# Split copies of the next pair's queries and keys, an earlier block of x, four maxima moved, and the bias added ahead in the last chunk

## The chip, the cores and the metric

One Trainium2 chip (trn2), eight cores. Each core computes one sequence of the batch of eight, with the same program and no traffic between cores. The metric is the device time of the slowest core, in microseconds (us). TensorE is PE in the rows, VectorE DVE, ScalarE ACT, GpSimd POOL, SyncE SP.

## The reference

Per sequence x is 2048 tokens by 1024.

```
c_q = x @ W_DQ;  c_kv = x @ W_DKV                      # latents, 256 wide
Q = [c_q @ W_UQ, rope(c_q @ W_QR)]                     # 16 heads of 64 + 32
K = [c_kv @ W_UK, rope(x @ W_KR) for all heads];  V = c_kv @ W_UV
w = softmax(causal(clip(Q K^T, -80, 80)) / sqrt(96))
x = layernorm(x + (w @ V) @ W_O)
# W' = fake_quant(W): scale = max|W| / 127, round, clip, times scale
h = gelu(x @ W_fc'^T + b_fc + 2 (x A_fc^T) B_fc^T)     # 4096 wide
y = h @ W_proj'^T + b_proj + 2 (h A_proj^T) B_proj^T
out = layernorm(x + y)
```

## The kernel before

The program is written engine by engine; each engine has its own queue in program order, and all order between engines is by counting semaphores (`then_inc`, `wait_ge`). Activations lie transposed, features on partitions and tokens along the free dimension.

**First projections.** x comes in four blocks of 512 tokens. A list `groups` holds the order of the groups of matmuls; group k writes PSUM bank (k + 4) mod 8 and waits until group k - 8 has been evicted. Stage A of a block is kv, kv, q, q, kr (the latents and the shared rotary key, 8 matmuls each); stage B is four times qr, qs, v, v (rotary queries, their swapped twin, values; 2 matmuls each), and for pair 0 also pq and pk (its queries and keys). The order is A0 A1 B0 A2 B1 A3 B2 B3. ScalarE evicts kv, q, v and pq; VectorE does kr, qr, qs and pk: L1049 and L1051 multiply by the rotation's tables RC and RDm, L1053 adds, L1056 and L1057 copy pair 0's keys. The loads of this stage are casting DMAs on GpSimd's queue (L521 to L535): wDKV, block 0 of x in four quarters, wDQ, wKR, the two tables, block 1 of x, wQR, wUV, block 2 and so on.

**Attention.** The 16 heads go as 8 pairs, each with NU = 36 units; a unit is one or two key tiles of 128 by up to 512 queries for both heads. For unit g TensorE makes scores (L623) into one of two PSUM slots PSD, ScalarE takes the exponential (L905) into PT, VectorE clips and masks it (L1142, L1146), and TensorE multiplies with V and with ones (L657, L663) five units later (`LAG`). Within pair c, behind the units 5, 12, 18 and 29 (`NEXT_AT`), there is a "next" item: TensorE produces queries and keys of pair c + 1 for one block of tokens (L635: four matmuls of queries into the slot's first bank, four of keys into its second, one semaphore step at the end), ScalarE copies head 0's half (L913) and VectorE head 1's (L1127). Item j + 2 reuses the slot of item j. There are 28 such items, 7 pairs by 4. They are numbered here in order of time.

Between the units VectorE takes the largest absolute value of the weights wFC and wPR (`absmax`, L1061, 64 pieces of 128x1024, through a ring of four buffers STG that GpSimd's queue fills, the first four pieces behind the loads of the projections), one behind each unit with g % 4 == 1 up to g = 253. The scales come from two reductions at g = 132 and 254. From g = 160 on VectorE also rounds the first pieces (L996, L1004).

**Output projection, layer norm, feed-forward.** 32 groups of output projection; the feed-forward runs over eight chunks of 256 tokens (`NTC`), up (L789), GELU on ScalarE (L961), down (L814) with the adapter last (L819). For each of the eight blocks dc of 128 features of a chunk, ScalarE evicts with scale and bias to PTMP (L970), VectorE adds it to y in XA (L1263) and ScalarE squares the sum (L977). In the first and last chunk TensorE sums each block (L753, L756) for the statistics; in the others VectorE gathers. Meanwhile VectorE centres and divides the chunk before (L1214, L1222). Behind the last block come L987, L1289, L950, L952, L1295, L1301 and the stores.

Of the kernel before, what the change touches and what calls it, by code (L numbers as in the profile page):

```python
# [26 lines left out]
TC = 256  # L27
# [90 lines left out]
def build():  # L118
# [202 lines left out]
    s_pr = sem("s_pr")  # L321
    s_pa = sem("s_pa")
    s_y2 = sem("s_y2")
    s_sq2 = sem("s_sq2")
# [16 lines left out]
    groups = []  # L341
    for stage, nb in (("A", 0), ("A", 1), ("B", 0), ("A", 2), ("B", 1), ("A", 3), ("B", 2), ("B", 3)):
        if stage == "A":
            groups += [("kv", nb, 0), ("kv", nb, 1), ("q", nb, 0), ("q", nb, 1), ("kr", nb, 0)]
            continue
        for g in range(4):
            groups += [("qr", nb, g), ("qs", nb, g), ("v", nb, 2 * g), ("v", nb, 2 * g + 1)]
            if g == 0 and nb >= 2:
                groups += [("pq", nb, 0), ("pk", nb, 0)]
        if nb == 1:  # L350
            groups += [("pq", 0, 0), ("pk", 0, 0), ("pq", 1, 0), ("pk", 1, 0)]
# [104 lines left out]
    def y2(t, dc):  # L456
        return xa(dc, TC * t, TC)
# [59 lines left out]
    def pool(e):  # L517
        def load(dst, src, done):
            e.dma_start(dst, src).then_inc(done, 16)

        load(WDKV[:, :], wDKV[:, :], d_w["dkv"])  # L521
        for i in range(4):
            load(XA[:, 1024 * i:1024 * i + 1024], xP[:, 1024 * i:1024 * i + 1024], d_x0[i])
        load(WDQ[:, :], wDQ[:, :], d_w["dq"])
        load(WKR[:, :], wKR[:, :], d_w["kr"])
        load(RC[0:32, :], ropeC[:, :], d_w["rc"])
        load(RDm[0:32, :], ropeD[:, :], d_w["rd"])
        load(XA[:, 4096:8192], xP[:, 4096:8192], d_x1[0])
        load(WQR[:, :], wQR[:, :], d_w["qr"])
# [40 lines left out]
    def pe(e):  # L570
# [59 lines left out]
        def produce(c, nb, slot):  # L630
            for k, (w, x) in enumerate(((WUQ, CQ), (WUK, CKV))):
                for l in range(2):
                    for i in range(2):
                        o = D * l + 128 * c + 64 * i
                        mm = e.matmul(PSD[slot][64 * i:64 * i + 64, 512 * k:512 * k + 512],  # L635
                                      w[:, o:o + 64],
                                      x[:, 2048 * l + 512 * nb:2048 * l + 512 * nb + 512],
                                      start=(l == 0), stop=(l == 1))
            mm.then_inc(s_prd, 1)

# [162 lines left out]
        def down(t, dc):  # L803
            n = 8 * t + dc
            if t == 0:
                e.wait_ge(s_q2, 32 + 4 * dc + 4)
            if dc >= 3:
                e.wait_ge(s_pa, n - 2)
            elif t == 1:
                e.wait_ge(s_pa, 8)  # L810
# [44 lines left out]
    def act(e):  # L855
# [43 lines left out]
        for j, (kind, a, nb) in enumerate(ITEMS):  # L899
# [11 lines left out]
            elif kind == "next":  # L911
                e.wait_ge(s_prd, 4 * a + nb - 3)
                e.copy(qk_of(a % 2, 0, nb), PSD[j % 2][0:64, 0:1024].rearrange(  # L913
                    "p (k t) -> p k t", k=2)).then_inc(s_qcp, 1)
        logarithm(4 * NPAIR - 1)
# [39 lines left out]
        for t in range(NTC):  # L955
# [9 lines left out]
            for dc in range(8):  # L965
                n = 8 * t + dc
                e.wait_ge(s_pr, n + 1)
                if n >= 2:
                    e.wait_ge(s_y2, n - 1)
                e.activation(PTMP[n % 2][:, 0:TC], dnb(t, dc),  # L970
                             AF.Identity, bias=BPRS[:, dc:dc + 1],
                             scale=SML[:, 5:6]).then_inc(s_pa, 1)
                e.wait_ge(s_y2, n + 1)
# [17 lines left out]
    def dve(e):  # L991
# [33 lines left out]
        for q in range(1, 4):  # L1025
            e.tensor_copy(RDm[32 * q:32 * q + 32, :], RDm[0:32, :]).then_inc(s_tab, 1)
        e.wait_ge(s_tab, 6)
        keys = queries = 0
        for k, (kind, nb, m) in enumerate(groups):
            bank = BK[(k + 4) % 8]  # L1030
            tok = slice(512 * nb, 512 * nb + 512)
            if kind in ON_DVE or kind == "pk":
                e.wait_ge(s_mm0, k + 1)
# [21 lines left out]
            elif kind == "pk":  # L1055
                e.tensor_copy(KH[0][0][0:64, tok], bank[0:64, 0:512])  # L1056
                e.tensor_copy(KH[0][1][64:128, tok], bank[64:128, 0:512]).then_inc(s_kcp, 1)  # L1057

        def absmax(ci):
            e.wait_ge(d_ax[ci % 4], 16 * (ci // 4 + 1))  # L1060
            e.tensor_reduce(MXW[:, ci:ci + 1], STG[:, 1024 * (ci % 4):1024 * (ci % 4) + 1024],  # L1061
                            AXX, ALU.max, apply_absolute_value=True).then_inc(s_ax, 1)

# [57 lines left out]
        for j, (kind, g, _) in enumerate(ITEMS):  # L1121

            if j + 1 < len(ITEMS):
                then, c, nb = ITEMS[j + 1]
                if then == "next":
                    e.wait_ge(s_prd, 4 * c + nb - 3)
                    e.tensor_copy(qk_of(c % 2, 1, nb), PSD[(j + 1) % 2][64:128, 0:1024].rearrange(  # L1127
                        "p (k t) -> p k t", k=2)).then_inc(s_kcp, 1)
                elif then == "scale":
# [15 lines left out]
            if ext > lo:  # L1145
                e.tensor_scalar(heads2(pt, lo, ext), heads2(pt, lo, ext), HI, LO, ALU.min,  # L1146
                                ALU.max).then_inc(s_clip, 1)
            if g % 4 == 1 and g < 256:
                absmax(g // 4)
            if g + 8 in SCALE_AT:  # L1150
# [93 lines left out]
        for t in range(NTC):  # L1244
# [9 lines left out]
            for dc in range(8):  # L1254
                n = 8 * t + dc
                if t == 0:
                    while kq <= quant_upto(dc):
                        quant_step(kq)
                        kq += 1
                e.wait_ge(s_pa, n + 1)  # L1260
                if t and dc == 0:
                    e.wait_ge(s_stm, STM[t])
                e.tensor_add(y2(t, dc), PTMP[n % 2][:, 0:TC], y2(t, dc)).then_inc(s_y2, 1)  # L1263
                if t:
# [127 lines left out]
```

## Time and profile before

| | |
|---|---|
| median of 3 runs | 1024.65 us (1024.17 to 1024.74) |
| profiled execution | 1025.31 us |
| its slowest core (core 5), first to last instruction | 1023.8 us (the others 1021.7 to 1022.9) |
| PE, PE weight load, DVE, ACT busy | 939.6, 636.9, 574.7, 622.9 us |
| first projections | until 91.4 us |
| attention with "next" items | 91.4 to about 400 us |
| granted clock, mean | 0.993 |

The profile is of one execution. Each row of a timeline has the start in us, the length in us, the engine, the line of the kernel, the operation, what it writes and reads, and how many follow one another; in brackets stands the idle time before it and who ended it. Matmuls are pipelined, so the next of the same shape starts before one has ended.

### The profile page before, as it was taken

To read this page: it belongs to the slowest core of one execution; us is meant where nothing else is said; L and a number is where in the kernel's file an instruction comes from. 1 tells how busy PE (TensorE), PEld (TensorE's weight loads), DVE (VectorE), ACT (ScalarE), POOL (GpSimd) and SP (SyncE) were. 2 spreads that over 40 slices of the span, in tenths; PEclk is the share of its full clock that TensorE was granted. 3 is DMA by queue.
4 is the path that set the end of the run, shared out by engine and by line. 5 is a ranking of instruction groups with operands and counts; after the bars stand their busy time and mean duration, and the time that the engine had idled before them with its cause. 6 is when DMAs were issued, how large, how long until landed. Compare 5 with 4: busy or idle time off the path is not lost.

```text
span 1023.8 us, 23204 instructions; the slowest of 8 cores (1021.7 to 1023.8 us)
## 1 busy us (share of the span) xinstructions
PE 939.6 (92%) x8172; PEld 636.9 (62%) x8172; DVE 574.7 (56%) x1161; ACT 622.9 (61%) x944; POOL 64.6 (6%) x113
## 2 busy tenths in 40 slices
PE   4898888898888878999999999999999999999995
PEld 1343444444444444444477888888888887888884
DVE  4459787878889898768998304224051331503213
ACT  1347999999999999978652252443524444253452
POOL 4000111111112111200000000000000000000000
PEclk9999999999999999999999999999999999999998
DMA  9932343443666644995458100000000000100002
GB/s 131 165 96 63 111 128 106 116 131 105 186 175 178 212 152 142 300 242 183 137 160 263 35 1 27 17 15 29 2 33 11 23 21 7 37 2 28 17 12 72
DMA packets 35583, 99.03 MB, mean 97 GB/s; under 512 B 4688, under 2 KB 13136, under 8 KB 35088
## 3 DMA queue, kind: packets, MB, share of 16 engines
q0 software_dynamic: 15504, 52.96, 20.2%
q1 hardware_dynamic: 19968, 44.60, 13.9%
q8 instruction: 69, 1.13, 0.5%
q14 instruction: 42, 0.34, 0.1%
HBM read 97.54 MB, written 8.39 MB: 103 GB/s over the span
## 4 chain that ended last, share of the span: by engine, by line
PE 61%; ACT 14%; DVE 10%; issue 9%; DMA 4%; POOL 0%; ACTq 0%; DVEq 0%; SPq 0%; POOLq 0%
PE PSD L814 17%; PE PSD L789 10%; ACT PT L905 8%; PE PSD L623 7%; PE PS L789 5%; PE BIG L789 5%; DVE QK L1127 3%; DMA XA<-xP 2%; PE PSD L587 2%; PE PSD L635 2%; ACT HH L961 2%; PE PS L814 2%; ACT RD L865 1%; PE PS L657 1%; PE PS L663 1%
## 5 line engine op out<-in xcount | busy, mean ns | idle before, releaser
L905 ACT ACTIVATE PT<-PSD 128x1024 bf16<-128x1024 f32 (+1 forms) x288 | 272.9, 979 | 15.6 <-PE PSD L623 11.2
L814 PE MATMUL PSD<-HH,RTP 128*128 128x256 bf16 x1856 | 214.1, 273 | 2.6 <-ACT HH L961 2.6
L623 PE MATMUL PSD<-QK 96*64 96x512 bf16 (+7 forms) x1280 | 173.4, 351 | 33.4 <-ACT PT L905 16.5
L814 PEld LDWEIGHTS PSD<-HH,RTP 128*128 128x128 bf16 x1856 | 180.3, 98 | 30.5 <-issue 9.7
L623 PEld LDWEIGHTS PSD<-QK 96*64 96x64 bf16 (+1 forms) x1280 | 61.7, 108 | 121.0 <-issue 112.0
L789 PE MATMUL PSD<-XA,RTF 128*128 128x256 bf16 x1104 | 126.2, 273 | 0.4 <-ACT HH L961 0.4
L1146 DVE TENSOR_SCALAR PT<-PT 128x1024 bf16<-128x1024 bf16 (+3 forms) x288 | 107.0, 378 | 31.9 <-ACT PT L905 29.7
L789 PEld LDWEIGHTS PSD<-XA,RTF 128*128 128x128 bf16 x1104 | 106.5, 98 | 15.5 <-issue 2.1
L1252 DVE TENSOR_SCALAR UPt<-PSD,SML 128x256 bf16<-128x256 f32 x8 | 3.9, 483 | 196.6 <-PE PSD L835 196.6
L1263 DVE TENSOR_TENSOR XA<-PTMP,XA 128x256 bf16<-128x256 f32 x64 | 27.2, 425 | 118.6 <-ACT PTMP L970 118.6
L970 ACT ACTIVATE PTMP<-PSD,BPRS,SML 128x256 f32<-128x256 f32 x58 | 32.6, 563 | 99.5 <-PE PSD L819 99.5
L961 ACT ACTIVATE HH<-PSD,BFCS,SML 128x256 bf16<-128x256 f32 x138 | 65.7, 573 | 43.6 <-PE PSD L800 39.7
L1061 DVE TENSOR_REDUCE MXW<-STG 128x1 f32<-128x1024 f32 x64 | 77.5, 1211 | 0.0
L657 PE MATMUL BIG<-PT,VP 128*64 128x512 bf16 (+3 forms) x384 | 70.0, 351 | 5.8 <-DVE XA L1067 5.6
L663 PE MATMUL BIG<-PT,ONES 128*64 128x512 bf16 (+3 forms) x384 | 70.1, 351 | 0.0
L734 PE MATMUL PSD<-XA,WOB 128*128 128x512 bf16 x256 | 60.1, 379 | 0.0
L789 PE MATMUL PS<-XA,RTF 128*128 128x256 bf16 x496 | 59.9, 273 | 0.0
L961 ACT ACTIVATE HH<-PS,BFCS,SML 128x256 bf16<-128x256 f32 x62 | 32.1, 569 | 45.2 <-PE BIG L800 43.3
L1142 DVE SCALAR_TENSOR_TENSOR PT<-PT,TRI 128x256 bf16<-128x256 bf16 (+1 forms) x96 | 48.8, 508 | 8.4 <-ACT PT L905 7.9
L789 PE MATMUL BIG<-XA,RTF 128*128 128x256 bf16 x448 | 53.5, 273 | 0.0
L789 PEld LDWEIGHTS PS<-XA,RTF 128*128 128x128 bf16 x496 | 47.2, 98 | 8.4 <-issue 3.0
L789 PEld LDWEIGHTS BIG<-XA,RTF 128*128 128x128 bf16 x448 | 43.8, 98 | 5.1
(211 smaller groups left out, 1212.9 us busy)
## 6 DMA issues: line engine op xcount, KB each, us to landing
STG<-wFCr POOLq DMA_DIRECT2D x32, 512.0 KB, 3.8
STG<-wPRr POOLq DMA_DIRECT2D x32, 512.0 KB, 4.1
QX<-wFCr SPq DMA_DIRECT2D x20, 512.0 KB, 5.8
STG<-wPRr SPq DMA_DIRECT2D x20, 512.0 KB, 5.3
XR<-xP POOLq DMA_DIRECT2D x16, 512.0 KB, 7.0
out<-OST SPq DMA_DIRECT2D x56, 128.0 KB, 1.9
STG<-wFCr SPq DMA_DIRECT2D x12, 512.0 KB, 8.0
XR<-wPRr SPq DMA_DIRECT2D x10, 512.0 KB, 6.4
```

The lines of the kernel that those rows point to most:

```text
L623: mm = e.matmul(PSD[slot][64 * hf:64 * hf + 64, 512 * i + at:512 * i + at + ext], KH[c % 2][i][0:rows, 128 * kt + 64 * hf:128 * kt + 64 * ...
L657: e.matmul(OB[n % 2][64 * i:64 * i + 64, lq:lq + ext], VP[:, o:o + 64], PTB[g % NPT][:, 512 * i + at:512 * i + at + ext], start=first, sto ...
L663: mm = e.matmul(DB[n % 2][64 * i:64 * i + 64, lq:lq + ext], ONES[:, :], PTB[g % NPT][:, 512 * i + at:512 * i + at + ext], start=first, sto ...
L734: mm = e.matmul(BK[s % 4][:, 0:512], WOB[:, 1024 * ds + 128 * hc:1024 * ds + 128 * hc + 128], xa(hc, 512 * nb, 512), start=(hc == 0), stop ...
L789: e.matmul(upb(t, oc), RTF[:, 1024 * oc + 128 * i:1024 * oc + 128 * i + 128], xa(i, TC * t, TC), start=(i == 0 and not (t and oc % 8 >= 4) ...
L814: e.matmul(dnb(t, dc), RTP[dc][:, 128 * f:128 * f + 128], HH[:, TC * f:TC * f + TC], start=(f == 0), stop=False)
L905: e.activation(heads2(PTB[a % NPT], 0, ext), heads2(PSD[j % 2], 0, ext), AF.Exp, scale=ISQ).then_inc(s_exp, 1)
L961: e.activation(HH[:, TC * oc:TC * oc + TC], upb(t, oc), AF.Gelu, bias=BFCS[:, oc:oc + 1], scale=SML[:, 2:3]).then_inc(s_gelu, 1)
L970: e.activation(PTMP[n % 2][:, 0:TC], dnb(t, dc), AF.Identity, bias=BPRS[:, dc:dc + 1], scale=SML[:, 5:6]).then_inc(s_pa, 1)
L1061: e.tensor_reduce(MXW[:, ci:ci + 1], STG[:, 1024 * (ci % 4):1024 * (ci % 4) + 1024], AXX, ALU.max, apply_absolute_value=True).then_inc(s_a ...
L1142: e.scalar_tensor_tensor(heads2(pt, 0, lo), heads2(pt, 0, lo), LO, TRI[:, 0:2 * lo].rearrange("p (h x) -> p h x", h=2), ALU.max, ALU.min). ...
L1146: e.tensor_scalar(heads2(pt, lo, ext), heads2(pt, lo, ext), HI, LO, ALU.min, ALU.max).then_inc(s_clip, 1)
```

## The change

Four edits.

1. In a "next" item the semaphore steps behind the four query matmuls and again behind the four key matmuls; each of the two copying engines copies the queries and then the keys, in two instructions of 64x512 instead of one of 64x1024.
2. `groups` starts with kv of block 0 and kv of block 1, then q and kr of block 0, q and kr of block 1; the load of block 1 of x stands ahead of wDQ, wKR and the two tables. The rest of both orders is as it was.
3. Four of the 64 maxima come in the first projections, ahead of the qr groups 0 and 2 of blocks 2 and 3 on VectorE. The others follow at the same units as before, four pieces further on, up to g = 237.
4. In the last chunk ScalarE adds the bias to y ahead of the matmuls' end, and VectorE multiplies the PSUM result by the scale and adds that sum, in one instruction that reads PSUM. TensorE's reuse of the bank then waits for VectorE.

```diff
@@ -320,6 +320,7 @@
     s_pa = sem("s_pa")
+    s_yb = sem("s_yb")
     s_y2 = sem("s_y2")
@@ -339,7 +340,11 @@
     groups = []
-    for stage, nb in (("A", 0), ("A", 1), ("B", 0), ("A", 2), ("B", 1), ("A", 3), ("B", 2), ("B", 3)):
+    for j in range(2):
+        groups += [("kv", j, 0), ("kv", j, 1)]
+    for j in range(2):
+        groups += [("q", j, 0), ("q", j, 1), ("kr", j, 0)]
+    for stage, nb in (("B", 0), ("A", 2), ("B", 1), ("A", 3), ("B", 2), ("B", 3)):
         if stage == "A":
@@ -521,11 +526,11 @@
             load(XA[:, 1024 * i:1024 * i + 1024], xP[:, 1024 * i:1024 * i + 1024], d_x0[i])
+        load(XA[:, 4096:8192], xP[:, 4096:8192], d_x1[0])
         load(WDQ[:, :], wDQ[:, :], d_w["dq"])
...
         load(RDm[0:32, :], ropeD[:, :], d_w["rd"])
-        load(XA[:, 4096:8192], xP[:, 4096:8192], d_x1[0])
         load(WQR[:, :], wQR[:, :], d_w["qr"])
@@ -636,7 +641,7 @@
                                       start=(l == 0), stop=(l == 1))
-            mm.then_inc(s_prd, 1)
+                mm.then_inc(s_prd, 1)
 
@@ -804,7 +809,9 @@
                 e.wait_ge(s_q2, 32 + 4 * dc + 4)
-            if dc >= 3:
+            if dc >= 3 and t == NTC - 1:
+                e.wait_ge(s_y2, n - 2)
+            elif dc >= 3:
                 e.wait_ge(s_pa, n - 2)
@@ -909,9 +916,11 @@
             elif kind == "next":
-                e.wait_ge(s_prd, 4 * a + nb - 3)
-                e.copy(qk_of(a % 2, 0, nb), PSD[j % 2][0:64, 0:1024].rearrange(
-                    "p (k t) -> p k t", k=2)).then_inc(s_qcp, 1)
+                to = qk_of(a % 2, 0, nb)
+                e.wait_ge(s_prd, 8 * a + 2 * nb - 7)
+                e.copy(to[:, 0, :], PSD[j % 2][0:64, 0:512])
+                e.wait_ge(s_prd, 8 * a + 2 * nb - 6)
+                e.copy(to[:, 1, :], PSD[j % 2][0:64, 512:1024]).then_inc(s_qcp, 1)
         logarithm(4 * NPAIR - 1)
@@ -964,12 +973,17 @@
                 n = 8 * t + dc
-                e.wait_ge(s_pr, n + 1)
                 if n >= 2:
                     e.wait_ge(s_y2, n - 1)
-                e.activation(PTMP[n % 2][:, 0:TC], dnb(t, dc),
-                             AF.Identity, bias=BPRS[:, dc:dc + 1],
-                             scale=SML[:, 5:6]).then_inc(s_pa, 1)
+                if t == NTC - 1:
+                    e.activation(PTMP[n % 2][:, 0:TC], y2(t, dc), AF.Identity,
+                                 bias=BPRS[:, dc:dc + 1]).then_inc(s_yb, 1)
+                else:
+                    e.wait_ge(s_pr, n + 1)
+                    e.activation(PTMP[n % 2][:, 0:TC], dnb(t, dc),
+                                 AF.Identity, bias=BPRS[:, dc:dc + 1],
+                                 scale=SML[:, 5:6]).then_inc(s_pa, 1)
                 e.wait_ge(s_y2, n + 1)
@@ -1025,10 +1039,20 @@
         e.wait_ge(s_tab, 6)
+        def absmax(ci):
+            e.wait_ge(d_ax[ci % 4], 16 * (ci // 4 + 1))
+            e.tensor_reduce(MXW[:, ci:ci + 1], STG[:, 1024 * (ci % 4):1024 * (ci % 4) + 1024],
+                            AXX, ALU.max, apply_absolute_value=True).then_inc(s_ax, 1)
         keys = queries = 0
...
             tok = slice(512 * nb, 512 * nb + 512)
+            if (kind, m) == ("qr", 0) and nb >= 2:
+                absmax(2 * nb - 4)
+            if (kind, m) == ("qr", 2) and nb >= 2:
+                absmax(2 * nb - 3)
             if kind in ON_DVE or kind == "pk":
@@ -1056,11 +1080,6 @@
 
-        def absmax(ci):
-            e.wait_ge(d_ax[ci % 4], 16 * (ci // 4 + 1))
-            e.tensor_reduce(MXW[:, ci:ci + 1], STG[:, 1024 * (ci % 4):1024 * (ci % 4) + 1024],
-                            AXX, ALU.max, apply_absolute_value=True).then_inc(s_ax, 1)
         def normalise(n):
@@ -1123,9 +1142,11 @@
                 if then == "next":
-                    e.wait_ge(s_prd, 4 * c + nb - 3)
-                    e.tensor_copy(qk_of(c % 2, 1, nb), PSD[(j + 1) % 2][64:128, 0:1024].rearrange(
-                        "p (k t) -> p k t", k=2)).then_inc(s_kcp, 1)
+                    to = qk_of(c % 2, 1, nb)
+                    e.wait_ge(s_prd, 8 * c + 2 * nb - 7)
+                    e.tensor_copy(to[:, 0, :], PSD[(j + 1) % 2][64:128, 0:512])
+                    e.wait_ge(s_prd, 8 * c + 2 * nb - 6)
+                    e.tensor_copy(to[:, 1, :], PSD[(j + 1) % 2][64:128, 512:1024]).then_inc(s_kcp, 1)
                 elif then == "scale":
@@ -1145,8 +1166,8 @@
                                 ALU.max).then_inc(s_clip, 1)
-            if g % 4 == 1 and g < 256:
-                absmax(g // 4)
+            if g % 4 == 1 and g < 240:
+                absmax(g // 4 + 4)
             if g + 8 in SCALE_AT:
@@ -1257,10 +1278,19 @@
                         kq += 1
-                e.wait_ge(s_pa, n + 1)
+                if t == NTC - 1:
+                    e.wait_ge(s_yb, dc + 1)
+                    e.wait_ge(s_pr, n + 1)
+                else:
+                    e.wait_ge(s_pa, n + 1)
                 if t and dc == 0:
                     e.wait_ge(s_stm, STM[t])
-                e.tensor_add(y2(t, dc), PTMP[n % 2][:, 0:TC], y2(t, dc)).then_inc(s_y2, 1)
+                if t == NTC - 1:
+                    e.scalar_tensor_tensor(y2(t, dc), dnb(t, dc), SML[:, 5:6],
+                                           PTMP[n % 2][:, 0:TC], ALU.mult, ALU.add
+                                           ).then_inc(s_y2, 1)
+                else:
+                    e.tensor_add(y2(t, dc), PTMP[n % 2][:, 0:TC], y2(t, dc)).then_inc(s_y2, 1)
                 if t:
...
```

## Rows read from the trace of the kernel before

**Rows 1.** The spans of the cores: core, span in us, mean granted clock.

```profile
core 5: 1023.8 us, clock 0.993
```

**Rows 2.** Busy us by engine in two stretches; then granted clock, DMA share, GB/s.

```profile
39.70:91.40 51.70, 51.13 (x225) 20.12 (x224) 35.85 (x61) 25.97 (x48) 0.00 (x0) 1.00 0.48 106
91.40:405.30 313.90, 268.90 (x2510) 139.85 (x2512) 266.74 (x504) 292.95 (x345) 43.13 (x71) 1.00 0.48 140
```

**Rows 3.** Timeline of TensorE: start, us, line, count, idle before and its releaser.

```profile
91.49 0.95 PE L623 MATMUL PSD<-QK 96*64 96x512 bf16 x8 [0.26 <-DVE RT L1051]
```

**Rows 4.** Timeline around the fourth "next" item, all engines, weight loads left out.

```profile
127.44 0.62 PE L635 MATMUL PSD<-CQ,WUQ 128*64 128x512 bf16 x4 [0.29 <-ACT PT L905]
...
127.86 0.62 PE L635 MATMUL PSD<-CKV,WUK 128*64 128x512 bf16 x4
...
128.58 1.01 ACT L913 CAST QK<-PSD 64x1024 bf16<-64x1024 f32 x1 [0.26 <-PE PSD L635]
128.60 1.23 DVE L1127 CAST QK<-PSD 64x1024 bf16<-64x1024 f32 x1 [0.77 <-PE PSD L635]
...
129.97 0.62 PE L623 MATMUL PSD<-QK 96*64 96x512 bf16 x4 [0.18 <-DVE QK L1127]
...
130.75 1.02 ACT L905 ACTIVATE PT<-PSD 128x1024 bf16<-128x1024 f32 x1 [0.21 <-PE PSD L623]
```

**Rows 5.** Timeline of VectorE at the copies of pair 0's keys.

```profile
65.53 0.68 DVE L1056 CAST QK<-PS 64x512 bf16<-64x512 f32 x1
66.22 0.69 DVE L1057 CAST QK<-PS 64x512 bf16<-64x512 f32 x1
```

**Rows 6.** Timeline of VectorE at the end of the first projections.

```profile
82.53 0.43 DVE L1053 TENSOR_TENSOR QRt<-RT,RT 128x512 bf16<-128x512 bf16 x1
83.06 0.69 DVE L1049 TENSOR_TENSOR RT<-PSD,RC 128x512 bf16<-128x512 f32 x1
83.67 0.68 DVE L1051 TENSOR_TENSOR RT<-PSD,RDm 128x512 bf16<-128x512 f32 x1
```

**Rows 7.** Timeline of ScalarE at two value evictions.

```profile
41.23 1.07 ACT L892 CAST VP<-PSD 128x512 bf16<-128x512 f32 x2 [2.66 <-PE PSD L613]
```

**Rows 8.** Line L1127, 28 copies: us and times that VectorE sat idle before it.

```profile
  PE PSD L635: 11.1, 17
```

**Rows 9.** Line L913, 28 copies: us and times that others waited for it.

```profile
  PE PSD L623: 1.6, 3
```

**Rows 10.** Timeline of the start, all engines.

```profile
5.82 0.57 POOL L519 DMA_DIRECT2D RDm<-ropeD  x1
...
16.88 3.40 PE L587 MATMUL PS<-XA,WDKV 128*128 128x512 bf16 x10 [0.60 <-DMA XA<-xP]
...
21.23 2.12 DVE L1023 COPY RC<-RC 32x2048 bf16<-32x2048 bf16 x3 [11.13 <-DMA RC<-ropeC]
...
29.14 5.30 PE L587 MATMUL PSD<-XA,WDKV 128*128 128x512 bf16 x16 [3.57 <-DMA XA<-xP]
```

**Rows 11.** DMA issues by tile, KB each, us from issue to landing.

```profile
RDm<-ropeD POOLq DMA_DIRECT2D x1, 128.0 KB, 16.1
```

**Rows 12.** Timeline of TensorE on core 7, block 1's first groups.

```profile
29.11 3.61 PE L587 MATMUL PSD<-XA,WDKV 128*128 128x512 bf16 x16 [2.72 <-DMA XA<-xP]
```

**Rows 13.** Busy us by engine in a stretch behind 29.14; the clock is the 0.50.

```profile
31.00:32.00 1.00, 1.00 (x4) 0.39 (x3) 0.00 (x0) 0.00 (x0) 0.00 (x0) 0.50 1.02 180
```

**Rows 14.** Timeline of VectorE late in attention, a maximum and what follows it.

```profile
383.44 1.21 DVE L1061 TENSOR_REDUCE MXW<-STG 128x1 f32<-128x1024 f32 x1
384.57 0.90 DVE L1146 TENSOR_SCALAR PT<-PT 128x1024 bf16<-128x1024 bf16 x2
```

**Rows 15.** Timeline of the tail of the last chunk, all engines.

```profile
1011.94 0.56 ACT L970 ACTIVATE PTMP<-PSD,BPRS,SML 128x256 f32<-128x256 f32 x1 [2.16 <-PE PSD L819]
1012.61 0.43 DVE L1263 TENSOR_TENSOR XA<-PTMP,XA 128x256 bf16<-128x256 f32 x1 [2.73 <-ACT PTMP L970]
...
1014.67 0.42 DVE L1289 SCALAR_TENSOR_TENSOR RS<-BIG,RS 128x256 f32<-128x256 f32 x1 [0.64 <-ACT RS L987]
```

## The prediction

> **What bounds the kernel now.** I read the spans of the cores first [rows 1]. The profiled execution took 1025.31 us, its slowest core's span is 1023.8, so 1.5 us lie outside it, and the execution was 0.66 us above the median of the runs, 1024.65. The sum below is a difference in the span of that core and is carried over to the median.
>
> Then the busy time by stretch [rows 2]. In the first projections, up to 91.4 us, TensorE is busy 51.1 of 51.7 us, so it looks like the bound. In attention, 91.4 to 405.3, ScalarE is busy 293 of 314 us, TensorE only 269. From the output projection on, TensorE is the bound to the end of the last chunk. The reader should see that ScalarE's 21 idle us in attention are all that edit 1 below can win, and that they lie almost wholly at the 28 "next" items.
>
> The timeline corrects the first reading. The first scores matmul of attention, at 91.49, was released by VectorE's multiply L1051 [rows 3], not by TensorE's own queue. TensorE had only 0.26 us of idle there, so both are near the bound, but VectorE is last: from 76 us on it runs without a gap. An instruction added to it there is paid for; one taken away would be worth at most 0.26.
>
> **Edit 1, queries and keys copied apart (28 places).** In the shown place [rows 4] the query matmuls begin at 127.44 and the key matmuls at 127.86. Both engines' copies begin 0.72 to 0.74 after the latter (128.58, 128.60). VectorE's ends at 129.83, the scores that reuse this PSUM slot start at 129.97, and the exponential behind them at 130.75, 0.21 late. The path is: products, VectorE's copy, scores, exponential.
> After the change VectorE can take the queries at 127.44 + 0.74 = 128.18 and the keys behind them. One 64x512 copy takes 0.69 [rows 5]. The trace has no two such copies from the same partitions one behind the other, so the step between them is bounded: 0.69, as between L1056 and L1057, which change from partitions 0-63 to 64-127 and do not overlap; or 0.61, as from L1049 (0.69 long) to L1051, which stay on the same partitions and overlap by 0.08 [rows 5, 6]. The new pair stays on its partitions, so I take 0.61. Then it ends at 128.18 + 0.61 + 0.69 = 129.48 instead of 129.83: 0.35 sooner (0.27 with 0.69). The rest of the path follows: TensorE is through with its attend matmuls by about 129.6, ScalarE with the exponential before by about 130.4, so the late exponential can come 0.35 sooner. ScalarE itself pays two copies of 0.59 that overlap by 0.11, 1.07 for 1.01 [rows 7, 4], which its 0.26 of waiting here hides.
> VectorE came to its copy early, and waited for the products, 17 times of 28; in 3 of these the scores wait for ScalarE's copy instead [rows 8, 9]. So 14 places gain: 14 x 0.35 = 4.9. In the other 11 VectorE is late (a maximum or a rounding lies ahead of the copy) and the pair costs 0.61 + 0.69 against 1.23: +0.06 each, 0.7; the 3 on ScalarE cost 0.06 each, 0.2. Net -4.0; at the first of the 14 VectorE has only 0.21 of slack, so I take -3.9. With no overlap on either engine: 14 x 0.27 = 3.8, less 11 x 0.15 and 3 x 0.17: net -1.6. The two ends are -1.6 and -3.9.
> The Trainium skill, VectorE: DVE Perf Modes, section The DRAIN you can't avoid, says that the next VectorE operation does not start until the pipe is empty, whatever the semaphores; by it a split copy always pays a second whole instruction and edit 1 is worth the lower end. The step of 0.61 behind an instruction of 0.69 in rows 6 does not agree.
>
> **Edit 2, second block of x ahead of four weights.** Today the last quarter of block 0 starts its matmuls at 16.88; RDm, the last of the four loads, has landed at 5.82 + 16.1 = 21.9; block 1 is waited for until 29.14 [rows 10, 11]. The four take 21.9 - 16.9 = 5.0 us of the queue, so block 1 comes at about 24.1. But TensorE does not wait during those 5 us now: it does block 0's query latents and rotary keys, from 20.28 (16.88 + 3.40) to 25.57 (29.14 - 3.57), 5.3 us. After the change these come behind block 1's kv groups. So TensorE idles 20.3 to 24.1, and has 5.3 us more left to do when it starts 5.0 us sooner: +0.3. WDQ is 512 of the four loads' 896 KB and would be there by 27, when its groups are due at 27.5 or later; the tables of the rotation land at 29, their copies (2.12 us for one table, RC) end by 33.3, about when block 0's rotary keys come; WQR is where it was in the queue. Nothing else is late.
> The clock: on this core block 1's first sixteen matmuls took 5.30 us instead of the 3.61 of core 7, at a granted clock of 0.50 [rows 10, 12, 13], that is 1.2 GHz in place of 2.4. TensorE had idled 3.57 us there, and 2.72 on core 7, the longest of the other seven. The new idle time is some 0.6 us longer on each core, 2.2 to 3.8 us worked out in the same way. If the slow core keeps its clock this time: -1.7; if another loses it, or this one for longer: +1.7. I take +0.3.
>
> **Edit 3, four maxima within the first projections.** Four reductions of 1.21 us go from VectorE's queue in attention, where towards its end they stand beside a ScalarE that is the bound and wait for nobody: 0 gained (their last one lies at g = 253, and no round or integer step moves). They come ahead of L1049 in blocks 2 and 3, all four ahead of the L1051 that releases attention. The step behind one is 1.13 [rows 14]; the add L1053 today needs 0.53 to the next multiply, 0.18 of it a wait for its result that the maximum hides [rows 6]: 1.13 + 0.35 - 0.53 = 0.95 each. Ahead of block 2 VectorE also has some 0.1 of slack: 3.7 in all. The bounds: 3.4 (0.26 more slack), and 4.8 with nothing hidden. Their data, four loads behind the rest of the queue, have landed long before they are read, from 75 on. The next four loads start earlier, beside the small rotary transfers, which are due 5 us after their issue. The later ring moves by 16 items; its other users wait for item counts, not for it. 0.
>
> **Edit 4, bias ahead in the last chunk.** Today ScalarE evicts at 1011.94 and VectorE adds at 1012.61 [rows 15]. Bias plus y is ready beforehand (ScalarE idles over 2 us between blocks of the last chunk) and VectorE would start where ScalarE does now: -0.65, once, since the seven blocks before lie behind TensorE's matmuls. PSUM operands cost no more in an operation of this size (0.42 for the VectorE operation on BIG a little later), so 0 to -0.67.
>
> **Sum.** +0.3 + 3.7 - 3.9 - 0.65 = -0.55, that is 1024.65 - 0.55 = 1024.1 us. A change is told from none here from about 0.2%, 2.05 us.
>
> **The rivals.**
> *The clock falls (slower).* TensorE's idle time after block 0's kv groups grows, right behind its first busy stretch, and it comes back at 1.2 GHz on the slowest core. Sixteen matmuls at 0.43 instead of 0.215 us are 3.4 us: -0.55 + 3.4 = +2.9, 1027.5. It decides from 12 such matmuls (2.6 us) on. For it: core 5, lost at 3.57. Against it: seven cores kept it, at up to 2.72. The Trainium skill, TensorE: Matmul & The Clock Gate, section What's actually happening, says that throttled is the default state and activity releases it; the 0.50 behind the wait agrees. Chance 0.12.
> *No overlap in the split copies.* Net -1.6 in place of -3.9: +1.75, 1026.4, still within 0.2% but at its edge. Chance 0.25; a third of it, with a maximum dearer than 0.95, ends above 0.2%.
> *The maxima are hidden.* If TensorE's queue were the real bound up to 91 us, 3.4 of the 3.7 would not be paid: -3.9, 1020.7. Against it stand the releaser in rows 3 and VectorE without a gap. Chance 0.08.
> *Clock kept everywhere and the copies at their best:* -0.55 - 1.7 = -2.25, 1022.4, just faster. For it: core 5 lost 1.7 us there and is the slowest by about 1 us. Against it: the idle time grows. Chance 0.13.
> *Forecast as summed*, within 1 us or so of 1024.1: 0.42.
>
> **How the numbers follow.** Faster: 0.08 + 0.13 and a little of the forecast's edge, 0.23. Slower: 0.12 + 0.08 = 0.20. Same: 0.57. The range: low end the fourth rival with 0.8 us for the copies' best case, 1021.6; high end the clock rival, 1027.6. It leaves out the hidden maxima and a second mishap.
>
> **What the profile after would show.** The first scores matmul 4 us later than 91.49 on this core (3.7 + 0.3), with VectorE as its releaser; block 1's kv groups from about 24.1 and block 1's rotary keys done where they are now; in attention the stretch from first scores to the last "next" item shorter by 2 to 4 us, the exponential behind a "next" item no longer 0.21 late in 14 places, and 0.8 late where a maximum lies ahead; the tail behind the last adapter matmul shorter by 0.65. I am wrong if the first scores matmul comes by 92, if attention is not shorter, or if the granted clock between 24 and 31 us is 0.5 on several cores.

## The result and the profile after

The changed kernel takes 1027.07 us (median of five, 1025.99 to 1029.81), the kernel before 1024.68 in the same runs. The ratio is 1.0029, with a 95% interval of 1.0018 to 1.0040: slower, by 1.8 to 4.1 us. The forecast was 1024.1, a gain of 0.55. The time lies in the range, but the sign is the wrong one. Here and below, medians, means and ratios leave out the executions in which the cores of a die ran longer at a lower clock, as one of the kernel before did at 1148 us.

The first thing to see is the spread. The spans of the cores in the changed kernel's profile:

```profile
core 3: 1022.5 us, clock 0.994
core 4: 1024.7 us, clock 0.991
core 5: 1025.5 us, clock 0.993
core 6: 1020.7 us, clock 0.995
```

They run from 1020.7 to 1025.5 us; those of the kernel before ran from 1021.7 to 1023.8 [rows 1]. The mean over the eight cores rose by 0.85 us (1022.55 to 1023.40), the slowest core by 1.7. So the cores differ in something that the sum on one core did not have. The timeline of TensorE's start shows the first part of it, here on core 5:

```profile
16.10 4.42 PE L592 MATMUL PS<-XA,WDKV 128*128 128x512 bf16 x10 [1.44 <-DMA XA<-xP]
22.44 6.41 PE L592 MATMUL BIG<-XA,WDKV 128*128 128x512 bf16 x16 [1.92 <-DMA XA<-xP]
28.69 3.62 PE L592 MATMUL PSD<-XA,WDQ 128*128 128x512 bf16 x16
...
39.49 1.04 PE L618 MATMUL BIG<-CQ,WQR 128*128 128x512 bf16 x4
```

The same on core 7:

```profile
23.08 5.30 PE L592 MATMUL BIG<-XA,WDKV 128*128 128x512 bf16 x16 [2.69 <-DMA XA<-xP]
```

And on core 3:

```profile
22.99 3.61 PE L592 MATMUL BIG<-XA,WDKV 128*128 128x512 bf16 x16 [1.94 <-DMA XA<-xP]
```

Block 1's sixteen kv matmuls take 6.41, 5.30 and 3.61 us. In the profile before, seven cores took 3.61 and one 5.30 [rows 10, 12]. After the change only cores 3 and 4 took 3.61; the other six took 4.95 to 6.41. The windows of the granted clock give it as half, 1.2 GHz, over some 3.4 us on cores 0, 1, 2, 6 and 7. Core 5 shows a granted 1.0 there in spite of its 6.41 us: its matmuls step at the pace that they had in the first group, before TensorE first sped up.

The second part is in the first units of attention, where the kernel before had a clock of 1.0 on all eight cores of its profile. The windows of core 4, with the clock as the third figure from the end:

```profile
75.00:92.00 17.00, 13.85 (x55) 4.50 (x56) 16.18 (x26) 8.41 (x17) 1.59 (x3) 1.00 0.53 153
92.00:95.40 3.40, 1.48 (x16) 0.79 (x16) 2.71 (x6) 2.23 (x4) 0.53 (x1) 1.00 0.51 152
95.40:98.80 3.40, 3.03 (x14) 0.68 (x16) 3.40 (x9) 2.86 (x4) 0.33 (x1) 0.56 0.01 5
```

TensorE's clock is halved there for 6.8 us on core 4, for 3.4 on cores 0 and 5. From the start of the first exponential to that of the last it is 344.2 us on core 4 and 340.8 to 342.2 on the others. Not all of the difference comes from the first units: core 4 had half its clock once more, for 3.4 us at 273 us, and core 2 did at 272.

Such single falls of 3.4 us later in attention are nothing new. The kernel before had one on five of its cores, at about 270, 318 or 361 us, here on core 0:

```profile
317.70:321.00 3.30, 3.30 (x22) 2.08 (x24) 2.96 (x8) 1.84 (x3) 0.74 (x2) 0.50 0.71 174
```

Its three cores without one took 343.8 to 343.9 us from first to last exponential, the five with one 345.0 to 345.5.

Ahead of it stands what the maxima do to TensorE on core 5. This is the timeline's row that answers to [rows 3]:

```profile
95.09 0.95 PE L628 MATMUL PSD<-QK 96*64 96x512 bf16 x8 [1.19 <-DVE RT L1075]
```

The fourth "next" item, as in [rows 4], weight loads left out:

```profile
131.54 0.62 PE L640 MATMUL PSD<-CQ,WUQ 128*64 128x512 bf16 x4 [0.29 <-ACT PT L912]
...
131.97 0.62 PE L640 MATMUL PSD<-CKV,WUK 128*64 128x512 bf16 x4
...
132.26 0.69 DVE L1147 CAST QK<-PSD 64x512 bf16<-64x512 f32 x1 [0.34 <-PE PSD L640]
132.32 0.57 ACT L921 CAST QK<-PSD 64x512 bf16<-64x512 f32 x1
...
132.78 0.59 ACT L923 CAST QK<-PSD 64x512 bf16<-64x512 f32 x1
...
132.88 0.69 DVE L1149 CAST QK<-PSD 64x512 bf16<-64x512 f32 x1
...
133.61 1.03 ACT L912 ACTIVATE PT<-PSD 128x1024 bf16<-128x1024 f32 x1 [0.24 <-PE PSD L628]
...
133.71 0.63 PE L628 MATMUL PSD<-QK 96*64 96x512 bf16 x4
```

The tail of the last chunk, as in [rows 15]:

```profile
1013.84 0.27 PE L826 MATMUL PSD<-UPt,BSP 128*128 128x256 bf16 x1
1014.22 0.48 DVE L1289 SCALAR_TENSOR_TENSOR XA<-PSD,SML,PTMP 128x256 bf16<-128x256 f32 x1 [2.67 <-PE PSD L826]
...
1014.85 0.27 PE L758 MATMUL BIG<-XA,ONEM 128*128 128x256 bf16 x1 [0.74 <-DVE XA L1289]
```

The first scores come at 95.09 instead of 91.49, VectorE still the releaser, and TensorE has idled 1.19 us ahead of them instead of 0.26. From the first rotary group of block 0 to these scores it is 55.6 us on each core, 51.8 before: +3.8. In the "next" item VectorE takes the queries 0.72 behind the start of their products and the keys 0.62 later; TensorE goes on to the scores at 133.71 without a wait, where it had waited 0.18 for VectorE. In the tail one VectorE instruction starts 0.38 behind the adapter matmul's start where ScalarE had started 0.43 behind it, and from that matmul to the end of the span it is 11.7 us instead of 12.3.

### The profile page after: what moved, and what is told of

The parts are those of the page before. It is cut to its first block, busy times and chain, and to the rows that moved or that the text cites. A ratio compares the mean times of both kernels' runs of the same rounds, so it can differ in the third digit from the quotient of the medians.

```text
span 1025.5 us, 23316 instructions; the slowest of 8 cores (1020.7 to 1025.5 us)
## 1 busy us (share of the span) xinstructions
PE 944.6 (92%) x8172; PEld 636.6 (62%) x8172; DVE 578.3 (56%) x1189; ACT 623.2 (61%) x972; POOL 64.4 (6%) x113
## 4 chain that ended last, share of the span: by engine, by line
PE 63%; ACT 15%; issue 8%; DVE 8%; DMA 4%; ACTq 0%; DVEq 0%; POOL 0%; SPq 0%; POOLq 0%
PE PSD L821 17%; PE PSD L794 10%; ACT PT L912 10%; PE PSD L628 7%; PE PS L794 5%; PE BIG L794 5%; PE PSD L640 3%; PE PSD L592 2%; DMA STG<-wPRr 2%; DMA XA<-xP 2%; ACT HH L970 2%; ACT RD L872 2%; PE PS L821 2%; PE PS L668 1%; PE PS L662 1%
## 5 line engine op out<-in xcount | busy, mean ns | idle before, releaser
L1293 DVE TENSOR_TENSOR XA<-PTMP,XA 128x256 bf16<-128x256 f32 x56 | 23.8, 425 | 98.6 <-ACT PTMP L984 98.6
L984 ACT ACTIVATE PTMP<-PSD,BPRS,SML 128x256 f32<-128x256 f32 x50 | 28.2, 565 | 84.1 <-PE PSD L826 84.1
```

## The experiments

Each was timed beside the kernel before, and the ratios have their 95% interval. First to last exponential is from start to start, as a mean over the eight cores where no core is named. A dip is a stretch with a granted clock of 0.5.

### Each edit alone

Edit 1 is the diff's change to the products, ScalarE's and VectorE's copies:

```diff
-            mm.then_inc(s_prd, 1)
+                mm.then_inc(s_prd, 1)
...
+                e.copy(to[:, 0, :], PSD[j % 2][0:64, 0:512])
+                e.wait_ge(s_prd, 8 * a + 2 * nb - 6)
+                e.copy(to[:, 1, :], PSD[j % 2][0:64, 512:1024]).then_inc(s_qcp, 1)
```

> Edit 1 alone. Theory A (the split copies win as priced, and the loss lies in the maxima and in TensorE's clock): 1024.7 - 3.9 = about 1020.8 us, attention from first to last exponential near 341 us instead of 345 on every core, and no core at 1.2 GHz in the first units of attention. Theory B (the split copies cost ScalarE, which is the bound, more than they give, and the loss lies here): between no change and 1027.

1021.36 us, ratio 0.9962 (0.9948 to 0.9976), so -3.9 us. First to last exponential is 341.1 us, 344.75 before; on cores without any dip it is 340.5 against 343.9, so 3.4 us. Theory A holds, near the size forecast. One thing it said does not: core 5 had half its clock for 3.4 us in the first units of attention. So this dip occurs without edit 3 too.

Edit 2 is the new order of `groups` and of the loads:

```diff
+    for j in range(2):
+        groups += [("kv", j, 0), ("kv", j, 1)]
+    for j in range(2):
+        groups += [("q", j, 0), ("q", j, 1), ("kr", j, 0)]
...
+        load(XA[:, 4096:8192], xP[:, 4096:8192], d_x1[0])
         load(WDQ[:, :], wDQ[:, :], d_w["dq"])
```

> Edit 2 alone. Theory A (block 1's kv groups come after an idle time that follows TensorE's first busy stretch, and the granted clock is 0.5 there on several cores): the slowest core 1.5 to 3.5 us later, 1026.2 to 1028.2, with a larger spread between executions than the kernel before. Theory B (the order costs only the 0.3 us of work moved behind the wait): 1024.9 to 1025.2 and no more spread than before.

1026.20 us, ratio 1.0013 (1.0003 to 1.0023): +1.3 us, less than A's range and more than B's. Executions went from 1025.5 to 1027.9. Three cores of the profile had a clock of 0.5 behind block 1's wait, with 5.30 us for the sixteen kv matmuls; two more took 4.89 and 5.14 us at a granted 1.0, like core 5 above. Core 0 kept its clock behind a longer wait than the 1.96 us behind which core 1 lost it (its rows stand further down):

```profile
23.74 3.61 PE L591 MATMUL BIG<-XA,WDKV 128*128 128x512 bf16 x16 [2.32 <-DMA XA<-xP]
```

Edit 3 is the four maxima ahead of blocks 2 and 3:

```diff
+            if (kind, m) == ("qr", 0) and nb >= 2:
+                absmax(2 * nb - 4)
+            if (kind, m) == ("qr", 2) and nb >= 2:
+                absmax(2 * nb - 3)
...
-            if g % 4 == 1 and g < 256:
-                absmax(g // 4)
+            if g % 4 == 1 and g < 240:
+                absmax(g // 4 + 4)
```

> Edit 3 alone. Theory A (VectorE is the bound at the end of the first projections): first scores matmul 3.8 us later than before, 1028.5; and on some cores the granted clock falls to 0.5 in the first units of attention, because TensorE waits more ahead of it: then up to 1029.5. Theory B (the loss of the whole change is not here; what is paid ahead of attention comes back where four maxima are missing at its end): 1024.7 to 1025.5, with attention shorter by the time by which it starts later.

1029.96 us, ratio 1.0043 (1.0030 to 1.0056): +4.4 us by the ratio, 4.9 by the medians. Nothing comes back: attention is not shorter but longer, 347.2 us as a mean on six of the cores, and these six had half their clock for 6.8 us in its first units. Each of the six also had one of the later dips of 3.4 us. On the other two it is 343.9 without any dip and 345.1 with one at 272 us. That is theory A, a little above its upper end in the medians.

Edit 4 is the bias ahead and the fused VectorE instruction:

```diff
+                    e.scalar_tensor_tensor(y2(t, dc), dnb(t, dc), SML[:, 5:6],
+                                           PTMP[n % 2][:, 0:TC], ALU.mult, ALU.add
+                                           ).then_inc(s_y2, 1)
```

> Edit 4 alone. Both theories: the tail behind the last adapter matmul 0.63 us shorter, 1024.0 to 1024.1. If the bank that TensorE reuses now waits longer for VectorE than for ScalarE: 1024.7 or more.

1024.72 us beside 1025.06, but the ratio is 1.0004 with an interval of 0.9981 to 1.0027. That is too wide to tell 0.6 us from nothing; one execution of 1037.3 us, beside ten from 1023.7 to 1026.0, makes it so. The 0.6 us are shown by the tail of the profile, 11.6 us from the last adapter matmul to the end against 12.3.

This run shows one thing more. Up to the last chunk its program is that of the kernel before, and yet four of its cores had a dip of 3.4 us in the first units of attention, here core 4:

```profile
93.50:96.70 3.20, 3.18 (x16) 1.39 (x18) 2.14 (x6) 2.07 (x3) 0.97 (x1) 0.50 0.14 19
```

That the profile of the kernel before shows none is the chance of one execution.

### Without the maxima

The whole change with edit 3 undone.

> The whole change without edit 3 (the maxima stay in attention). Theory A (the edits add up: copies -3.9, order +1.3 and more where TensorE's clock falls, bias -0.6): 1021.5, and no dip of the granted clock in the first units of attention on any core. Theory B (the order alone is what spoils the sum, whatever the maxima do): above 1023.5.

1022.48 us, ratio 0.9975 (0.9965 to 0.9985). That is 1 us above A's figure and well below B's. Cores 4 and 7 had a dip in the first units, so "on no core" was wrong, but each was of 3.4 us; none was of 6.8.

### The maxima where VectorE is idle

Edit 3 alone, placed elsewhere:

```diff
-            if (kind, m) == ("qr", 0) and nb >= 2:
-                absmax(2 * nb - 4)
-            if (kind, m) == ("qr", 2) and nb >= 2:
-                absmax(2 * nb - 3)
+            if (kind, nb) == ("kr", 3):
+                for ci in range(4):
+                    absmax(ci)
```

> Edit 3 alone, but all four maxima ahead of block 3's kr group, where VectorE sits idle for 5.7 us in the kernel before. Theory A (edit 3 costs what VectorE's full stretch ahead of attention makes it cost, and the four are worth nothing at the end of attention): no change, 1024.4 to 1025.2, first scores matmul where it was. Theory B (maxima so early cost by their memory traffic or by loads that start early): 1026 or more, although VectorE has the time.

1024.94 us, ratio 1.0000 (0.9991 to 1.0010). The result is that of theory A. The same four reductions and the same earlier loads cost nothing there, and four maxima fewer at the end of attention gain nothing.

### TensorE kept busy

Edit 2 alone, with matmuls on old data ahead of the wait. They write a bank that the group behind them starts anew.

```diff
+                if (kind, nb, m) == ("kv", 1, 0):
+                    for i in range(8):
+                        e.matmul(bank[0:cols, 0:512], w[:, 0:cols], xa(i, 0, 512),
+                                 start=True, stop=True)
                 if nb:
                     e.wait_ge(d_x1[nb - 1], 16)
```

> Edit 2 alone, with eight matmuls of 128x512 on old data ahead of the wait for block 1 (their result is overwritten by the group behind them), so that TensorE is busy in the wait. Theory A (what edit 2 costs is the fall of TensorE's clock): granted clock 1.0 behind the wait on all or nearly all cores, 1024.7 to 1025.4, and a smaller spread than edit 2 alone. Theory B (it costs by the order of the work): 1026.0 or more, as edit 2 alone, whatever the clock.

1024.48 us, ratio 0.9996 (0.9987 to 1.0005), against 1.0013 (1.0003 to 1.0023) without them. Between the two ratios lie 1.7 us, with an uncertainty of about 1.4. The mean over the cores, of all executions, says the same with less noise: +1.3 us against the kernel before with edit 2 alone, -0.1 with the extra matmuls. The clock was 1.0 behind the wait on all eight cores. The timeline of TensorE on its slowest core, 3:

```profile
16.64 4.42 PE L595 MATMUL PS<-XA,WDKV 128*128 128x512 bf16 x10 [0.78 <-DMA XA<-xP]
20.86 2.25 PE L588 MATMUL BIG<-XA,WDKV 128*128 128x512 bf16 x8
23.59 3.61 PE L595 MATMUL BIG<-XA,WDKV 128*128 128x512 bf16 x16 [0.48 <-DMA XA<-xP]
```

And in edit 2 alone on its slowest core, 1:

```profile
16.11 4.34 PE L591 MATMUL PS<-XA,WDKV 128*128 128x512 bf16 x10 [1.11 <-DMA XA<-xP]
22.42 5.30 PE L591 MATMUL BIG<-XA,WDKV 128*128 128x512 bf16 x16 [1.96 <-DMA XA<-xP]
```

The eight extra matmuls fill 20.86 to 23.1; the sixteen behind the wait take 3.61 us, not 5.30. More work on TensorE, less time. That is theory A, except for the spread: ten of the eleven executions lie between 1023.6 and 1024.9, one at 1027.3. Core 1 of edit 2 alone is the slowest for one more reason: from its last exponential to its end it took 589.1 us, the other cores 585.8 to 587.4, with two waits of TensorE of 1.28 and 1.94 us at 555 and 566 us. What one slowest core shows is thus not the price of the edit.

The profiles of all fourteen kernels together say it most clearly. They are of one execution each, of eight cores:

| kernels | profiles | TensorE's idle time ahead of block 1's sixteen kv matmuls, mean | cores on which the sixteen took over 3.62 us |
|---|---|---|---|
| without edit 2 | 8 | 2.0 us | 1 of 64 |
| with edit 2, alone or with others | 3 | 2.1 us | 15 of 24 |
| with edit 2 and the eight matmuls | 3 | 0.3 us | 0 of 24 |

The idle time is as long with the edit as without it. What the edit changes is where it stands.

Edit 3 alone, with one more matmul per group in block 3:

```diff
+            if nb == 3 and kind in ("qr", "qs", "v"):
+                e.matmul(bank[:, 0:512], WDQ[:, 0:128], xa(0, 0, 512), start=True, stop=True)
```

> Edit 3 alone, as in the second experiment with it, but each qr, qs and v group of block 3 begins with one more matmul of 128x512 on old data, which its own first matmul overwrites: TensorE is busier for 16 x 0.215 = 3.4 us in a stretch in which it waits for VectorE anyway. Theory A (edit 3 costs 3.8 us of VectorE and, behind that, a fall of TensorE's clock in the first units of attention): first scores matmul still near 92 to 93, no dip of the clock behind it on most cores, first to last exponential near 344.5 instead of 347.3, and 1.0 to 2.5 us less than edit 3 alone: 1027 to 1028.5. Theory B (the longer attention of edit 3 alone is due to loads or to VectorE's order, not to the clock): 1029 to 1030.5, as edit 3 alone.

The timeline of TensorE on core 1, the slowest in both profiles, at the first "next" item, with edit 3 alone:

```profile
97.86 1.06 PE L623 MATMUL PSD<-QK 96*64 96x512 bf16 x4 [0.35 <-ACT PT L905]
98.77 1.06 PE L635 MATMUL PSD<-CQ,WUQ 128*64 128x512 bf16 x4
99.60 1.09 PE L635 MATMUL PSD<-CKV,WUK 128*64 128x512 bf16 x4
```

Its busy time and clock (the third figure from the end) from 92 to 104 us:

```profile
92.00:104.00 12.00, 9.46 (x66) 4.35 (x68) 9.73 (x19) 8.62 (x10) 1.49 (x2) 0.72 0.28 89
```

The timeline with the extra matmuls:

```profile
97.54 0.62 PE L625 MATMUL PSD<-QK 96*64 96x512 bf16 x4 [0.39 <-ACT PT L907]
98.45 0.62 PE L637 MATMUL PSD<-CQ,WUQ 128*64 128x512 bf16 x4 [0.29 <-ACT PT L907]
98.88 0.62 PE L637 MATMUL PSD<-CKV,WUK 128*64 128x512 bf16 x4
```

And its busy time and clock:

```profile
92.00:104.00 12.00, 9.32 (x86) 4.36 (x83) 10.50 (x21) 10.81 (x14) 2.17 (x3) 1.00 0.29 89
```

The query matmuls of this item take 0.83 us to the key matmuls, and 0.43 with the extra ones; the clock is 0.72 and 1.00. Seven of eight cores had no dip in the first units, and first to last exponential is 344.7 us, as in the kernel before, against 346.5. That is theory A's mechanism. The time is another matter: 1029.10 us, ratio 1.0041 (1.0027 to 1.0054), where edit 3 alone has 1.0043, and above the 1027 to 1028.5 of theory A; the two ratios do not tell the kernels apart. The means over the cores, of all executions, do to some degree: +4.0 us against the kernel before, +4.8 with edit 3 alone.

Over all profiles, a dip of 6.8 us in the first units is seen only where the maxima stand as edit 3 places them and TensorE has no extra matmuls, on 7 of 16 cores. It is on none of 16 with the extra matmuls, and on none of the 80 cores of the ten other profiles. Dips of 3.4 us there are seen in all three sets, on 2 of 16, 4 of 16 and 17 of 80.

The whole change with both sets:

> The whole change with both sets of extra matmuls on old data: eight in the wait for block 1, and one ahead of each qr, qs and v group of block 3. Theory A (what the forecast missed is TensorE's clock at two places): granted clock 1.0 from 20 to 120 us on nearly all cores, attention from first to last exponential near 341 us, 1024.6 to 1026, that is 1.5 to 2.5 us below the whole change, with less spread. Theory B (the clock costs little on the slowest core; one of the terms without it, copies or maxima, was mis-sized): 1026.5 or more.

1025.34 us, ratio 0.9997 (0.9970 to 1.0024); the change as it was has 1027.07 and 1.0029. No core had a dip at the start, three had 3.4 us in the first units, none 6.8; first to last exponential is 341.4 us, 341.7 in the change as it was. The time lies in A's range, 1.7 us below the change, but the interval is wide, and the spread (1024.6 to 1027.6) is not clearly smaller. One execution of the kernel before, of 1038 us, widens the interval and lowers the ratio; without it the ratio of the means is 1.0008, still below the interval of the whole change. The mean over the cores is 1021.4 us, as in the kernel before without that execution.

### A version that beats both

Edits 1 and 4 alone:

> Edits 1 and 4 alone, the foot of the version with the later maximum. Theory A (edits add up): 1024.65 - 3.9 - 0.6 = 1020.1, and the later maximum is then worth the 3.5 us from here to its 1016.6. Theory B (edit 4 gives nothing on the slowest core): 1020.8.

1021.76 us, ratio 0.9970 (0.9958 to 0.9982), above either theory's figure and not told from edit 1 alone.

On top of it, the maximum of unit 17 comes behind unit 18:

```diff
-            if g % 4 == 1 and g < 256:
-                absmax(g // 4)
+            if (g % 4 == 1 and g % NU != 17) or g % NU == 18:
+                ci = g // 4
+                if ci < 64:
+                    absmax(ci)
```

> Edits 1 and 4 on the kernel before, and the maximum that stood behind unit 17 of each pair, ahead of VectorE's copies of the third next item, comes behind unit 18, behind these copies. Theory A (in those 7 places of 28 the scores wait 0.7 to 0.8 us for a VectorE that is late because of the maximum, and ScalarE with them): 7 x 0.6 = 4 us off edits 1 and 4, 1016 to 1017. Theory B (the late maximum only moves the wait to VectorE's clips, whose results TensorE needs five units later): 1020.3, as edits 1 and 4 alone.

1016.61 us, ratio 0.9920 (0.9906 to 0.9933), 5.1 us below its foot and so more than the 4 us of theory A. The timeline of the third "next" item, in edits 1 and 4 alone (core 3):

```profile
111.61 1.21 DVE L1071 TENSOR_REDUCE MXW<-STG 128x1 f32<-128x1024 f32 x1
...
112.86 0.69 DVE L1138 CAST QK<-PSD 64x512 bf16<-64x512 f32 x1
...
113.47 0.69 DVE L1140 CAST QK<-PSD 64x512 bf16<-64x512 f32 x1
...
114.31 0.52 PE L624 MATMUL PSD<-QK 96*64 96x128 bf16 x8 [0.75 <-DVE QK L1140]
```

And with the later maximum (core 5):

```profile
113.23 0.69 DVE L1138 CAST QK<-PSD 64x512 bf16<-64x512 f32 x1 [0.34 <-PE PSD L636]
...
113.85 0.69 DVE L1140 CAST QK<-PSD 64x512 bf16<-64x512 f32 x1
...
114.68 0.52 PE L624 MATMUL PSD<-QK 96*64 96x128 bf16 x8
...
115.18 1.21 DVE L1071 TENSOR_REDUCE MXW<-STG 128x1 f32<-128x1024 f32 x1
```

The maximum stood between TensorE's products and VectorE's copy; the copy of the queries began 1.55 us behind the products' start (111.31), now 0.73 (112.50), and TensorE's 0.75 us of waiting is gone. Behind the copy the maximum holds up nobody.

All four edits with each cost mended:

> All four edits, with the maxima ahead of block 3's kr group, eight matmuls on old data in the wait for block 1, and the maximum of unit 17 behind unit 18. Theory A (edits 2 and 3 give nothing even when their costs are mended): 1016.2 to 1017.2, as the version without them. Theory B (block 1 of x sooner is worth something once the clock holds): 1015.5 or less.

1015.46 us, ratio 0.9909 (0.9894 to 0.9924). It is the fastest measured and lies at the edge of theory B, but its interval overlaps that of the version without edits 2 and 3, so neither theory is decided.

## Why the prediction was wrong

The rival that came true is "the clock falls", which had a chance of 0.12. The step that failed is the last sentence of edit 2: "I take +0.3", and with it a sum on one core in which a fall of TensorE's clock costs nothing, neither behind block 1's wait nor in the first units of attention. The sign that the prediction named for being wrong, a granted clock of 0.5 on several cores, came, on five cores and between 21 and 27 us instead of 24 and 31.

That the time stands in the range, close to the rival's 1027.5, is in part luck. The rival has all sixteen matmuls at half the clock, 3.4 us; they lost 1.3 to 1.7 us on five cores and 2.8 on core 5. The rest comes from a place that the rival doesn't name.

1. **Edit 2, forecast +0.3.** Alone it is +1.3 (1.0003 to 1.0023). Block 1 came at 21.3 to 23.1 us, 5 to 7 us sooner where the sum had 5.0 (on core 5 at 22.4 instead of 24.1), and the first rotary groups start within 2 us of where they did. What was missing is the clock: five cores of eight fell to 1.2 GHz behind the wait and a sixth had not yet left it. The prediction took the length of the idle time as the measure, 3.57 us lost and 2.72 kept, and saw it grow by 0.6 us on each core (its own figures for core 5 give 0.25). It did not grow: 2.3 us in the mean over the cores, 2.2 before, and 1.92 instead of 3.57 on core 5. After the change cores that idled 1.96 to 2.91 us lost the clock and others that idled 1.87 and 1.94 kept it. What differs from before is that the idle time stands right behind the first dense stretch; the rival says so, but its chance and the +0.3 go by the length alone. Why a wait costs the clock there, where one of the same length later doesn't, the runs do not show. That the clock is the cost is shown by the extra matmuls, which bring 1.0013 down to 0.9996 and hold the clock on all 24 cores that were profiled with them.
2. **Edit 3, forecast +3.7.** The delay of attention is +3.8, as worked out: 0.95 for each maximum. But alone it is +4.4 by the ratio. The prediction let TensorE wait in this stretch for free. It waits several times between 75 and 95 us, then 1.2 us ahead of the first scores, and with edit 3 alone its clock is then halved for 6.8 us on six cores. I estimate the price of such a dip at 1.6 to 2.0 us: these cores took 346.6 to 347.5 us, 343.9 is what a core without a dip takes, and the later dip that each had costs 1.1 to 1.6 by the kernel before. Keeping TensorE busy takes 0.7 us off the mean over the cores; on the slowest core it brought no difference that the runs resolve. In the whole change one core had the long dip and two a short one, so there this second place costs less. The forecast knew the rival only at the start, not here.
3. **Edit 1, forecast -3.9.** Measured -3.9 (-5.3 to -2.5). The choice between the two bounds was right: the two copies follow at 0.62, not at 0.69. The size was a little high: first to last exponential is 3.4 us shorter on cores without a dip, and the mean over the cores falls by 3.2. The places where a maximum lies ahead of the copy still wait, as forecast. The Trainium skill's section The DRAIN you can't avoid (VectorE: DVE Perf Modes) is not to be read as a full stop behind every operation: it says itself that "a next op that is not held starts earlier", which the prediction left out. The 0.62 behind a length of 0.69 agrees.
4. **Edit 4, forecast -0.65.** The tail is shorter by 0.6 us in the profiles; the ratio neither shows nor denies it.
5. **The sum.** By the ratios of each edit alone: -3.9 + 1.3 + 4.4 + 0.4 = +2.2, the last term being unclear by 2.4 either way; the whole measured +3.0 (+1.8 to +4.1). The means over the cores, without the two executions near 1038 us, are steadier. The edits alone give -3.2 + 1.3 + 4.8 - 0.8 = +2.1 and the whole +1.5. With the extra matmuls edits 2 and 3 are at -0.1 and +4.0, which makes -0.1, and the whole with both sets is at 0.0. So in the mean over the cores the clock is the missing term; the half microsecond that is left to the forecast is no more than the errors of the single terms. On the slowest core, with an interval of 0.5%, the runs do not prove that nothing else is missing.
6. **One core for eight.** The sum was a difference on one core, the metric is the maximum over eight. The mean over cores in the five executions is 1023.0 us, in those of the kernel before beside the experiments 1021.4 to 1021.6: +1.5. The median of the slowest rose by 2.4. In these runs a loss that strikes some cores in each execution costs the slowest more than the mean. The prediction's core 5 was also a special case: it is the one core of 64 that had lost its clock at this place without the edit.

## What to carry to other kernels

An edit that moves TensorE's idle time close behind its first dense work, or makes it wait several times in a row, must be priced with a fall of its clock, also when each wait is short and no longer than before. When the fall strikes single cores, in one execution these and in the next others, one profile of one core tells little: count the cores over several profiles, with the edit and without. Before moving work from one stretch to another, look for the stretch in which the engine is idle, not for the stage in which the kernel as a whole looks light: the same four maxima cost 4.4 us in one place and nothing 7 to 21 us earlier. A small instruction ahead of a copy that others wait for is worth moving behind it before the copy itself is made shorter.

## What the runs showed of the hardware

- In one profile (edit 2 alone) TensorE fell to 1.2 GHz behind an idle time of 1.96 us on core 1 and kept 2.4 GHz behind 2.32 us on core 0: the length of the wait alone does not tell. In the first units of attention its clock fell with no single idle time above 1.2 us, and a granted clock of 0.5 for 3.4 us came up there on 17 of 80 cores in kernels without edit 3's placing of the maxima.
- With eight matmuls of no use, 2.2 us of them, a kernel measured 1.7 us faster (ratios 1.0013 and 0.9996 to the kernel before).
- Two VectorE copies of 64x512 out of PSUM, from the same partitions, followed at 0.62 with a length of 0.69; ScalarE's followed at 0.46 with a length of 0.57.
- A VectorE operation on two f32 operands of 128x256, one in PSUM, with a scale from memory, took 0.48 us, where the add of two operands in memory took 0.43.
